# Expert outputs written to a place of their own for each choice, and summed in the merge

## The edit

Each row now carries, after its 256 channels, the four chosen experts, two zeros and four weights, and then a number from which the target row is found and the ranks 0 to 4. In the expert stage ScalarE fetches the number of the group's expert; VectorE compares the four chosen ones with it, and from the match gets weight and target row `4 * token + choice`. The output row is written there, without an addition. All target rows are set to zero during attention. The merge reads x1 and the four rows of each token. Event counts and constants that follow from this are left out below.

```diff
-ROW = 256 + 1 + 32
+ROW = 256 + 4 + 6 + 6
...
 # build_attention, VectorE: the row's columns
-                    eng.tensor_scalar(xs3[:, :, C:C + 1], token[:, :].unsqueeze(2), float(T * fin_of(part)), None, ALU.add
+                    eng.tensor_scalar(xs3[:, :, C + 10:C + 11], token[:, :].unsqueeze(2), float(K * T * fin_of(part)), None, ALU.add
                                       ).then_inc(tagged.sem, 1)
-                    dve.wait_ge(routed, part, 5)
-                    eng.tensor_scalar(xs3[:, :, C + 1:], v3(sm), gates[:, 1:2], None, ALU.mult).then_inc(tagged.sem, 1)
+                    eng.memset(xs3[:, :, C + K:C + K + 2], 0.0).then_inc(tagged.sem, 1)
+                    eng.tensor_copy(xs3[:, :, C + 11:C + 16], ranks[:, :].unsqueeze(1).broadcast_to([128, NQ, K + 1])).then_inc(tagged.sem, 1)
...
+                    eng.tensor_copy(xs3[:, :, C:C + K], best.rearrange("p (k q) -> p q k", k=K)).then_inc(tagged.sem, 1)
+                    eng.tensor_scalar(xs3[:, :, C + K + 2:C + 2 * K + 2], wt.rearrange("p (k q) -> p q k", k=K), gates[:, 1:2], None, ALU.mult
+                                      ).then_inc(tagged.sem, 1)
...
 # build_attention, SyncE: the zeros
-                elif what == "rows_b":
-                    eng.dma_start(tiles(scr["sums1"], fin_of(part)), zero[:, :].unsqueeze(1).broadcast_to([128, NQ, C])
-                                  ).then_inc(zeroed.sem, 16)
+                elif what == "whole":
+                    at = K * T * (next_of(part) if it[1] == 0 else part.b) + K * T // 4 * it[1]
+                    eng.dma_start(scr["sums"][bass.ds(at, K * T // 4), :].rearrange("(p q) c -> p q c", q=NQ),
+                                  zero[:, :].unsqueeze(1).broadcast_to([128, NQ, C])).then_inc(zeroed.sem, 16)
...
 # build_experts, ScalarE
-                act_.wait_ge(xin_in[g % U], part, g // U + 1)
-                act_.wait_ge(evicted, part, g - (U - 1))
-                eng.copy(wcol[g % U][:, :].unsqueeze(2), xin[g % U][:, :, bass.ds(e + (C + 1), 1)]).then_inc(weighed.sem, 1)
+                act_.wait_ge(named, part, 4 * (g - U) + 1)
+                eng.copy(ecol[g % U][:, :], down[:, bass.ds(e, 1)]).then_inc(weighed.sem, 1)
...
 # build_experts, VectorE
-                dve.wait_ge(added[u % 2], part, g // 2 - (U // 2 - 1))
-                eng.tensor_copy(tok[u][:, :].unsqueeze(2), xin[u][:, :, C:C + 1]).then_inc(named.sem, 1)
+                dve.wait_ge(weighed, part, g + 1)
+                at = 4 * g
+                tail = xin[u][:, :, C + K:].rearrange("p q (a k) -> p q a k", a=2)
+                eng.tensor_scalar(same[g % UO][:, :, 2:], xin[u][:, :, C:C + K], ecol[u][:, 0:1], None, ALU.is_equal
+                                  ).then_inc(named.sem, 1)
+                dve.wait_ge(named, part, at + 1)
+                eng.tensor_tensor(terms[:, :, :, :], tail, same[g % UO][:, :, :].unsqueeze(2).broadcast_to([128, 2, 2, K + 2]),
+                                  ALU.mult).then_inc(named.sem, 1)
+                dve.wait_ge(named, part, at + 2)
+                eng.tensor_reduce(found[u][:, :, :], terms[:, :, :, :], AX.X, ALU.add).then_inc(named.sem, 1)
+                dve.wait_ge(named, part, at + 3)
+                dve.wait_ge(added[g % UO], part, g // UO - (U // UO - 1))
+                eng.tensor_copy(tok[u][:, :].unsqueeze(2), found[u][:, :, 1:2]).then_inc(named.sem, 1)
...
-                dve.wait_ge(added[i], part, g // 2 - (UO // 2 - 1))
+                dve.wait_ge(added[g % UO], part, g // UO)
                 for q in range(2):
-                    op = eng.tensor_scalar(yo[g % UO][:, q, :], py[i][:, q, :], wcol[u][:, q:q + 1], None, ALU.mult)
+                    op = eng.tensor_scalar(yo[g % UO][:, q, :], py[i][:, q, :], found[u][:, q, 0:1], None, ALU.mult)
...
 # build_experts, GpSimd
-                pool.wait_ge(added[i], part, g // 2)
                 for q in range(2):
                     eng.indirect_dma_start(
-                        scr[f"sums{i}"], bass.IndirectOffsetOnAxis(ap=tok[u][:, q:q + 1].bitcast(U32), axis=0),
-                        yo[g % UO][:, q, :], None, compute_op=ALU.add).then_inc(added[i].sem, 16)
+                        scr["sums"], bass.IndirectOffsetOnAxis(ap=tok[u][:, q:q + 1].bitcast(U32), axis=0),
+                        yo[g % UO][:, q, :], None).then_inc(added[g % UO].sem, 16)
...
 # build_merge: eight buffers of four rows to a token, x1 four sequences ahead
             for b in range(B):
-                for i in range(2):
-                    eng.wait_ge(come[i][b], 16)
-                eng.tensor_tensor(both[0][:, b, :, :], both[0][:, b, :, :], both[1][:, b, :, :], ALU.add).then_inc(added, 1)
+                f = four[b % NB]
+                eng.wait_ge(came[b], 16)
+                eng.tensor_tensor(f[:, :, 0:2, :], f[:, :, 0:2, :], f[:, :, 2:4, :], ALU.add).then_inc(pairs, 1)
+                eng.wait_ge(pairs, b + 1)
+                eng.tensor_tensor(f[:, :, 0, :], f[:, :, 0, :], f[:, :, 1, :], ALU.add).then_inc(halves, 1)
+                eng.wait_ge(halves, b + 1)
+                eng.wait_ge(come[b], 16)
+                eng.tensor_tensor(base[:, b, :, :], base[:, b, :, :], f[:, :, 0, :], ALU.add).then_inc(added, 1)
...
-                eng.dma_start(both[1][:, b, :, :], rows(scr["sums1"], b)).then_inc(come[1][b], 16)
+                if b >= NB:
+                    eng.wait_ge(added, b - NB + 1)
+                eng.dma_start(four[b % NB][:, :, :, :],
+                              scr["sums"][K * b * T:K * (b + 1) * T, :].rearrange("(p q k) c -> p q k c", q=NQ, k=K)).then_inc(came[b], 16)
```

More of the change, by code:

```diff
@@ L101 @@
 RB = 7
-LOADS, LATE, CONSTS = 4 + 2 + 4 + 2, 5 + 1, 19
+LOADS, LATE, CONSTS = 4 + 2 + 4 + 2, 5 + 1, 20
 KINDS = ("cq", "q", "k", "ck0", "ck1", "ck2", "ck3")
@@ L383, in build_attention @@
         token = sb("token", [128, NQ])
+        ranks = sb("ranks", [128, K + 1])
         zero = sb("zero", [128, C])
@@ L445, in build_attention @@
         routed = event("routed", M=40, L=40, X=40)
-        tagged = event("tagged", M=2, L=2, X=2)
+        tagged = event("tagged", M=5, L=5, X=5)
         setup = event("setup", P=4)
@@ L454, in build_attention @@
         masked = event("masked", **each(16))
-        blanked = event("blanked", X=4)
+        blanked = event("blanked", X=5)
         low = event("low", P=14, F=14, M=14)
@@ L482, in build_attention @@
         xs_in = event("xs_in", 16, M=1, L=1, X=1)
-        zeroed = event("zeroed", 16, M=1, L=1, X=1)
+        zeroed = event("zeroed", 16, P=1, F=4, M=4, L=3)
         walled = event("walled", 16, L=30, X=10)
@@ L877, in item @@
                 elif what == "fill" and it[1] == 1:
-                    act.wait_ge(blanked, part, 4)
+                    act.wait_ge(blanked, part, 5)
                     for at in held["behind"]:
@@ L960, in tables @@
                 per = lambda v: v.unsqueeze(1).broadcast_to([128, NC2, E])
-                dve.wait_ge(blanked, part, 4)
+                dve.wait_ge(blanked, part, 5)
                 read(dve, part, ("rank",))
@@ L1272, in item @@
                     pool.wait_ge(xs_in, part, 1)
-                    pool.wait_ge(tagged, part, 2)
+                    pool.wait_ge(tagged, part, 5)
                     eng.indirect_dma_start(
@@ L1345, in pool_program @@
                      allow_small_or_imprecise_dtypes=True).then_inc(consts.sem, 1)
-            eng.iota(token[:, :], pattern=[[128, NQ]], base=0, channel_multiplier=1,
+            eng.iota(ranks[:, :], pattern=[[1, K + 1]], base=0, channel_multiplier=0,
+                     allow_small_or_imprecise_dtypes=True).then_inc(consts.sem, 1)
+            eng.iota(token[:, :], pattern=[[128 * K, NQ]], base=-1, channel_multiplier=K,
                      allow_small_or_imprecise_dtypes=True).then_inc(consts.sem, 1)
@@ L1367, in pool_program @@
                      allow_small_or_imprecise_dtypes=True).then_inc(blanked.sem, 1)
-            eng.memset(blank[:, :, 0:C], 0.0).then_inc(blanked.sem, 1)
-            eng.iota(blank[:, :, C:], pattern=[[128, 2], [0, 1 + E]], base=tokens, channel_multiplier=1,
+            eng.memset(blank[:, :, 0:C + 10], 0.0).then_inc(blanked.sem, 1)
+            eng.memset(blank[:, :, C + 11:], 1.0).then_inc(blanked.sem, 1)
+            eng.iota(blank[:, :, C + 10:C + 11], pattern=[[128, 2], [0, 1]], base=K * tokens, channel_multiplier=1,
                      allow_small_or_imprecise_dtypes=True).then_inc(blanked.sem, 1)
@@ L1433, in item @@
                     sp.wait_ge(tabled, part, 2)
-                    sp.wait_ge(blanked, part, 4)
+                    sp.wait_ge(blanked, part, 5)
                     for at in first_free(mybir.EngineType.SP, 0):
@@ L1467, in second @@
                         read(sp, part, ("shared", q))
-                    eng.dma_start(tiles(scr["sums0"], fin_of(part)), xr[:, :, :]).then_inc(x1_out.sem, 16)
```

(79 more changed lines are left out.)

## The computation

```python
x = x + tanh(g_xattn) * xattn(layernorm(x), ctx)     # this sum is called x1 below
xf = layernorm(x)
weights, indices = top_k(softmax(xf @ Wg), 4)
for e in range(32):
    pos = nonzero(pair_expert == e, size=C)          # pairs (token, choice) of this expert, up to a capacity
    y = y.at[tok].add(silu(xg @ W1[e]) * (xg @ W3[e]) @ W2[e] * w)
z = silu(xf @ Ws1) * (xf @ Ws3) @ Ws2
out = x + tanh(g_ffn) * (y + z)
```

## The kernel as it stood

| | us |
|---|---|
| median of 3 runs | 4,501.08 |
| the profiled execution's span | 4,474.7 |
| attention, up to about | 3,700 |
| last indirect DMA of the experts issued by GpSimd | 4,403.06 |
| first load of the merge issued | 4,411.01 |

### Its profile

The page is one execution under the profiler, slowest core; times in us unless marked ns, Lnnn a source line. Parts: engine busy times, 40 slices in busy tenths (PEclk is TensorE's granted clock), DMA queues, the critical chain, the costliest instruction groups (busy, mean ns, idle before and its releaser), DMA issues. The chain is left out here.

```text
span 4474.7 us, 87781 instructions
## 1 busy us (share of the span) xinstructions
PE 4082.6 (91%) x30693; PEld 1736.8 (39%) x30693; DVE 3527.4 (79%) x7733; ACT 2661.6 (59%) x5523; POOL 1646.9 (37%) x2168
## 2 busy tenths in 40 slices
PE   5999999999999999999999999999999993988881
PEld 2333333333333333333333333333333322777771
DVE  6888888898989898989898989898989753444442
ACT  1666666666666676767576666666666570545440
POOL 1122323232323242423232323232323222788883
PEclk7999999999999999999999999999999996999996
DMA  4233434343434343434343434343434345888988
GB/s 132 69 93 86 123 87 121 88 120 85 122 84 123 86 119 90 114 95 114 95 114 95 111 87 118 88 121 87 120 87 120 101 119 179 151 150 150 150 149 253
DMA packets 353211, 514.12 MB, mean 115 GB/s; under 512 B 84628, under 2 KB 190724, under 8 KB 352832
## 3 DMA queue, kind: packets, MB, share of 16 engines
q1 hardware_dynamic: 258192, 378.10, 31.6%
q0 software_dynamic: 87728, 115.39, 14.2%
q10 hardware_dynamic: 6912, 15.67, 1.1%
HBM read 288.49 MB, written 201.27 MB: 109 GB/s over the span
## 5 line engine op out<-in xcount | busy, mean ns | idle before, releaser
L808 ACT ACTIVATE prob<-ring 128x512 f32<-128x512 f32 (+3 forms) x4352 | 2119.9, 565 | 966.6 <-PE ring L593 956.5
L1011 DVE TENSOR_REDUCE pmx<-ring 128x1 f32<-128x512 f32 (+1 forms) x3328 | 1982.2, 659 | 143.6 <-PE ring L675 129.3
L593 PE MATMUL ring<-stacks 64*128 64x512 bf16 (+1 forms) x8704 | 1247.0, 365 | 52.8 <-issue 32.2
L617 PE MATMUL outs<-prob,vt 128*32 128x512 f32 x8704 | 1083.5, 570 | 14.3 <-POOL prob L1215 13.5
L593 PEld LDWEIGHTS ring<-stacks 64*128 64x128 bf16 (+1 forms) x8704 | 323.3, 95 | 1108.3 <-issue 549.8
L675 PE MATMUL ring<-stacks 64*128 64x512 bf16 x3072 | 623.7, 385 | 16.1 <-DVE pmx L1011 7.1
L1285 POOL TENSOR_TENSOR split<-rest,split 128x512 bf16<-128x512 f32 (+1 forms) x224 | 218.4, 975 | 916.0 <-DVE split L1105 913.8
L1731 POOL DMA_INDIRECT scratch_sums<-e_yo,e_tok x320 | 495.9, 1550 | 116.8 <-issue 89.0
L1011 DVE TENSOR_REDUCE mc<-ring 128x1 f32<-128x128 f32 (+3 forms) x1024 | 428.5, 480 | 53.5 <-PE ring L700 52.7
L1703 DVE TENSOR_SCALAR e_yo<-e_py,e_wcol 128x256 f32<-128x256 f32 x320 | 140.1, 479 | 286.2 <-DMA scratch_sums<-e_yo,e_tok 286.2
L1215 POOL TENSOR_SCALAR_AFFINE_SELECT prob<-prob 128x512 f32<-128x512 f32 x256 | 166.4, 650 | 470.5 <-ACT prob L808 468.7
(11 more groups left out here) (168 smaller groups left out, 3688.3 us busy)
## 6 DMA issues: line engine op xcount, KB each, us to landing
stacks<-scratch_parts SPq DMA_DIRECT2D x1512, 64.0 KB, 3.4
stacks<-scratch_parts SPq DMA_DIRECT2D x756, 68.1 KB, 2.7
scratch_parts<-split SPq DMA_DIRECT2D x64, 768.0 KB, 3.8
e_xin<-scratch_slots SPq DMA_DIRECT2D x160, 289.0 KB, 3.5
scratch_parts<-split SPq DMA_DIRECT2D x32, 816.8 KB, 4.4
num<-oc POOLq DMA_DIRECT2D x256, 64.0 KB
den<-scratch_inverses POOLq DMA_DIRECT2D x63, 256.0 KB, 6.5
ct<-in_ctx_t_dram SPq DMA_DIRECT2D x16, 800.5 KB, 4.5
```

What stands on the lines that cost most here:

```text
L593: mm = eng.matmul(dst[0:m, q0:T], kst[g][step][on, pair, k0:k0 + m], qst[g][step][on, pair, qc + q0:qc + T], start=step == 0, stop=step == 1)
L617: mm = eng.matmul(po[32 * j:32 * j + 32, q0:T], vt[ch][0:m, VW * vi + VE * hl:VW * vi + VE * hl + 32], prob[0:m, n % 2, j, q0:T], start=kt ...
L808: eng.activation(prob[0:m, n % 2, j, q0:T], pm[0:m, PLANS[part.kind].bank[i], q0:T], ACT.Exp, scale=SCALE).then_inc(exped.sem, 1)
L1011: eng.tensor_reduce(dst, src, AX.X, ALU.max).then_inc(free_of(part, it, side), 1)
```

## Expected

GpSimd was taken to bound the expert stage, TensorE after the change, and full DMA engines the merge; -70 + 61 + 5 - 1 = -5 us gave 4,496 us, range 4,472 to 4,530.

## Timing with the edit

Run time went down by 0.95%.

The changed kernel takes 4,458.57 us (median of 4 runs, 4,455.12 to 4,467.55) against 4,503.2 us of the kernel before (4 runs): a ratio of 0.9905 with a 95% interval of 0.9885 to 0.9924, so 45 us faster.

A forecast was written before the change was run, and what follows sets the result against it.

The forecast's parts named there:

- GpSimd as the pace, and the price of a plain write: Expert stage: GpSimd sets the pace at 3.7 us a group; plain indirect writes at 987 ns bring it to 2.6 us.
- The forecast's way to the other side: Expert stage: an indirect write costs GpSimd 1.55 us regardless, stays 3.7 us a group; merge's 66 us stand alone: 4,566 us.
- TensorE's pace afterwards: Expert stage: without the addition, TensorE's 3.31 us a group become the pace, saving 160 x 0.40 = 64 us.
- GpSimd's backlog: End of the expert stage: GpSimd ends without its last adds following one another after TensorE is done, 6 us saved.
- The merge: Merge: 50.3 MB instead of 25.2 at 413 GB/s costs 61 us more, the last batch 5 us more.
- the last batch: End of the merge: four units of 1.23 us of adding and a store behind its load, 5 us more.
- Zeros and rows: Zeros go out under attention where DMA engines have room; narrower rows shorten fills and loads: 0 to -3 us.
- Attention unchanged: Attention stage: the change was taken to act only in the expert stage and the merge; no term for attention.

## Review

### Why the prediction was wrong

The prediction was 4,496 us, a change too small to call. Measured were 4,458.57 us, 45 us less than before and below the range of 4,472 to 4,530.

The main cause of the gain is the addition taken out of the indirect DMA. GpSimd set the expert stage's pace with two indirect DMAs of 1.55 us to a group; without the addition they take 0.97 us, TensorE becomes the pace, and the stage shrinks from 618 and 622 us (two traces) to 532. Both sides of it were run: with the addition alone taken out of the old kernel, which leaves out the sum over a token's experts, it took 4,419 us instead of 4,505, and with the addition alone put back into the new one 4,535 instead of 4,459. The merge takes back 69 us. Of the rest, about 6 us are the fills and first loads between the stages, and some 19 us a shorter attention.

Two steps failed: the sum took TensorE's pace in the expert stage from a stretch that holds the slower start (a gain of 70 us in the stage was forecast, 86 to 90 came), and it had no term for attention (some 19 us). Between the forecast of 5 us less and the 45 measured, the stage makes about 18 us, attention 19, the fills and first loads 5, and the merge 3 the other way.

**GpSimd as the pace, and the price of a plain write.** Right. It was priced by the scatter of the attention stage, 0.99 us, and measured 0.97. The forecast's way to the other side, 1.55 us with or without the addition, fell.

**TensorE's pace afterwards.** This term was mis-sized: 3.31 us a group was forecast, 3.18 came. A group has 16 matmul records, and the 3.31 were worked out from 242 records in the 50 us from 3,800 us on, a window that holds the stage's start, and whose mean granted clock is 0.96. Its first 5.8 us have 19 records at a mean clock of 0.66; the other 44.2 us have 225 at 1.00, which is 3.14 us a group. The timeline of the same trace shows it too, in the groups after that start:

```profile
3805.82 0.60 PE L1593 MATMUL e_pt<-e_ident,e_xin 128*128 128x128 f32 x4
...
3821.55 0.60 PE L1593 MATMUL e_pt<-e_ident,e_xin 128*128 128x128 f32 x4
```

These transposes are five groups apart, 15.73 / 5 = 3.15 us each. With 3.18 against the 3.71 us of the kernel before, the 160 groups save 160 x (3.71 - 3.18) = 85 us where 64 were forecast. With the 6 us granted for GpSimd's backlog the forecast came to 70; the traces show 86 to 90.

**The merge.** Nearly right: 66 us forecast, 69 measured (63.7 to 132.8). Its two parts were off in opposite directions. The 50.3 MB moved at 420 to 426 GB/s once under way, not at 413. The tail was longer than the 5 us forecast for the last batch: for the last 19.5 us the DMA engines are busy for 36%, while VectorE works off batches at 4.7 us each. It waited for x1 before that (38.8 us in six waits); the program issues those loads one after each store, but that this is what makes them late was not run. The Trainium skill, DMA: Bandwidth & Descriptors, section Where 436 GB/s comes from, gives 435 GB/s as what the 16 ports of SBUF carry; the 426 here lie just below.

**Zeros and rows.** No cost of the zeros shows, as forecast: with three quarters of them left out the kernel took 4,463 us against 4,459, in runs that spread over 20 us. The stretch of fills and first loads is 6 to 7 us shorter, where 0 to 3 were allowed.

**Attention unchanged.** This is the step that failed in kind. The sum had no term for attention, which the change touches in a few small VectorE operations only. But one of those it removes, a multiply of 128x128 numbers (0.29 us), lies ahead of the ranking matmuls of each sequence. Behind these matmuls the granted clock falls from 2.4 to 1.2 GHz in some sequences and not in others; sequences with the fall have 10.2 us at half clock and take 228.2 to 229.0 us, most others have 3.4 us of it and take about 225.4. With the multiply put back into the new kernel alone it took 4,491 us, 28 us more by the ratios to the kernel before; with it taken out of the old one alone, 4,486.5 beside 4,508. Attention's end implied by the medians, the time less the 2 us outside the span and the other stages of the traces, moved from about 3,722.3 to 3,703.6 us: some 19 us. That figure is what is left over, so the sum -88 + 69 - 6 - 19 = -44 meets the 45 measured by the way it is made; what bears it out are the 22 and 28 us of the two runs with the multiply.

That the multiply costs attention time is shown; why the clock falls in a given sequence isn't settled. TensorE was idle a little longer ahead of the fall in two sequences with it (0.78 and 1.42 us of 30) than in one without (0.61), but in one trace of the kernel before, sequences with 0.77 us of idle time are found with and without the fall, and the same program has 1 such sequence of 13 in one execution and 10 in another. The 28 us of putting the multiply back, which brought a wait with it, and the 22 of taking it out differ by less than their noise of 8 to 10 us.

### What to carry to other kernels

Take the pace of the next engine from a stretch in which that engine already runs unhindered at its full clock, not from one that holds the stage's start: here the difference was 21 of 85 us. An indirect DMA that adds cost GpSimd 1.6 times as much as one that writes (1.55 against 0.97 us), and writing each contribution to a place of its own pays as long as the extra bytes of the later sum, at the rate of the DMA engines, cost less than the stage saves. Before the traces of two kernels are subtracted, take a second trace of the one: here 24 us of the 27 between two traces of the same kernel lay in one stage.

### What the runs showed of the hardware

- An indirect DMA of 128 rows of 1 KB occupies GpSimd for 1.55 us with an addition and 0.97 us without, in either kernel, with its targets in two shared arrays or in a row to each choice. The DMA engines' busy share in the changed kernel's expert stage falls with it, from 0.88 to 0.59, while the rate rises from 146 to 170 GB/s.
- TensorE's granted clock falls to half here for some 3.4 us or 6.8 us at a time. Over 104 sequences of this attention stage in eight traces, 3.4 us at half clock go with 225.4 us on average, 6.8 with 226.9 and 10.2 with 228.6, so 3.4 us of it cost some 1.6 us.
- 0.29 us of VectorE work ahead of the ranking matmuls moved the kernel by 22 us (taken out of the old one) and 28 (put back into the new one). The fall behind these matmuls came in 11 of 13 sequences with the multiply put back, and in 6, 1 and 2 in the three traces of the changed kernel's family without it; in the old kernel's family it came in 1, 10 and 10 with the multiply and in 7 without.
- Loads of 2 MB, 16 KB to a partition in one piece, and 512 KB stores together moved at 426 GB/s in 94 us of the changed merge, against 413 GB/s for 512 KB loads and stores in the one before.
